# Maxima subtracted on VectorE, sums over tokens on TensorE, logits by two row halves, four product buffers

### What is the reference?

```python
B, L, D, H, K = (8, 256, 128, 16, 31)
b, l, d_model = x.shape
d = d_model // H
avg = jnp.cumsum(x, axis=1) / jnp.arange(1, l + 1, dtype=x.dtype)[None, :, None]
ci = avg.reshape(b, l, H, d).transpose(0, 2, 1, 3).reshape(b * H, l, d)
pc = ci @ W_pe + b_pe
dyn, gate = (pc[..., :K], pc[..., K:])
stt = jnp.broadcast_to(stt_energy, (b, H, 1, K)).reshape(b * H, 1, K)
energy = stt + jax.nn.sigmoid(gate) * dyn
w = jax.nn.softmax(energy, axis=-1)
...
padded = jnp.pad(ci, ((0, 0), (K - 1, 0), (0, 0)))
out = jnp.zeros((b * H, l, d), dtype=x.dtype)
for kk in range(K):
    out = out + w[:, :, kk:kk + 1] * padded[:, kk:kk + l, :]
```

### Which lines change?

VectorE subtracts the maxima, in place in `gated`, and `e_sub` is gone. The sum over tokens of a group is made by TensorE: the normalized rows are multiplied by a matrix of ones from the diagonal on (`up_to`), each tile's matmul also adding its total to all later tokens of the group; VectorE adds what earlier groups left (`carry`, one column) and multiplies by the inverse counts in one operation. For the logits, each of two halves of the array's rows holds eight heads and makes both gate and dynamic logits of these in one matmul, the halves writing to the two banks of a pair; constants are laid out for that. The products go to four buffers, two of which share their place with the expert rows. The orders of VectorE, GpSimd and TensorE follow.

```diff
+        _, io_two = carve(rows_io)
+        _, prod_more = carve(rows_io)
...
-        xb = two("xb", [P, CT, SLOT_W])
+        xb = io_two("xb", [P, CT, SLOT_W])
         send_at = two("send_at", [P, CT], u32)
-        yb = two("yb", [P, CT, C])
+        yb = io_two("yb", [P, CT, C])
...
-        cum = two("cum", [P, GN])
+        carry = two("carry", [P, 1])
         ci = two("ci", [P, GN])
         th = conv_two("th", [P, H, KP])
...
-        e_sub = conv_two("e_sub", [P, H, KP])
         eT = conv_two("eT", [P, 4, GN])
-        prod = prod_two("prod", [P, 4, GN])
+        prod = prod_two("prod", [P, 4, GN]) + prod_more("prod", [P, 4, GN])
...
-        bank = [ctx.enter_context(nc.psum_tensor(f"bank{n}", [P, 512], fp32)) for n in range(8)]
+        pair = [ctx.enter_context(nc.psum_tensor(f"pair{n}", [P, 2, 512], fp32)) for n in range(2)]
+        bank = [t[:, n, :] for t in pair for n in range(2)]
+        bank += [ctx.enter_context(nc.psum_tensor(f"bank{n}", [P, 512], fp32)) for n in range(4, 8)]
...
+
+        def twice(i, q, j):
+
+            return 2 * tile(i, q, j) - SEED
...
-            eng.memset(ones_f[:, :], 1.0)
+            eng.memset(up_to[:, :], 1.0).then_inc(s["rooted"], 1)
+            eng.wait_ge(s["rooted"], 1 + SEED)
+            eng.affine_select(out=up_to[:, 0:P], in_=up_to[:, 0:P], compare_op=ALU.is_ge, fill=0.0,
+                              base=0, pattern=[[1, P]], channel_multiplier=-1)
...
-            def sub(i, q, j):
-
-                eng.wait_ge(s["max_ready"], tile(i, q, j))
-                eng.wait_ge(s["eT_ready"], tile(i, q, j) - 2)
-                eng.tensor_tensor(e_sub[j % 2][:, :, :], gated[j][:, :, :],
-                                  over(running[j % 2][:, :, K - 1], 2, KP), ALU.subtract).then_inc(s["sub_ready"], 1)
...
             scale_shift("z", 0)
             for g in range(-1, NG + 2):
                 old, late, next_ = g - 2 in ALL, g - 1 in ALL, g + 1 in ALL
...
                     scatter(*row(g - 2), 1, range(6, 8))
-                if next_:
-                    sub(*row(g + 1), 0)
                 if old and late and g < NG:
-                    scatter(*row(g - 2), 1, range(4, 6))
-                if next_:
-                    sub(*row(g + 1), 1)
-                if old and late and g < NG:
-                    scatter(*row(g - 2), 1, range(6, 7))
-                if next_:
-                    sub(*row(g + 1), 2)
-                if old and late and g < NG:
-                    scatter(*row(g - 2), 1, range(7, 8))
-                if next_:
-                    sub(*row(g + 1), 3)
+                    scatter(*row(g - 2), 1, range(4, 8))
                 if g + 2 in ALL:
                     scale_shift("z", g + 2)
             settle(B - 1, 1)
...
             def tanh(i, q, j):
-                eng.wait_ge(s["gate_ready"], tile(i, q, j))
+                eng.wait_ge(s["logits_in"], twice(i, q, j))
                 eng.wait_ge(s["gated_ready"], tile(i, q, j) - 2)
-                eng.activation(th[j % 2][:, :, :], bank[j % 2][:, :].rearrange("p (h k) -> p h k", h=H),
+                eng.activation(th[j % 2][:, :, :].rearrange("p (n h) k -> p n (h k)", n=2), pair[j % 2][:, :, HH * KP:],
                                ACT.Tanh, scale=0.5).then_inc(s["tanh_ready"], 1)
...
-                                            over(same_head[:, :], 2, K), ALU.mult))
-                    chain(eng.tensor_tensor(gate_w[:, :, 0:K], over(wpe_sb[:, K:2 * K], 1, H),
-                                            over(same_head[:, :], 2, K), ALU.mult))
+                    chain(eng.tensor_tensor(half_head[:, :], same_head[:, 0:HH], same_head[:, HH:H], ALU.add))
+                    chain(eng.tensor_tensor(part_row[:, :], ident[:, 0:3], ident[:, P // 2:P // 2 + 3], ALU.add))
+                    for part in range(2):
+                        chain(eng.tensor_tensor(logit_w[:, part, :, 0:K], over(wpe_sb[:, K * part:K * (part + 1)], 1, HH),
+                                                over(half_head[:, :], 2, K), ALU.mult))
...
-                    at = 32 * (step - 7)
+                    at = step - 7
+                    flat = [t[:, :, :, :].rearrange("p a h k -> p (a h k)") for t in (bpe_hi, bpe_parts)]
                     chain(eng.tensor_copy(bpe_hi[:, :, :, :], bpe_sb[:, :, :, :]))
-                    chain(eng.tensor_copy(bpe_parts[at:at + 1, :, :, :], bpe_hi[at:at + 1, :, :, :]))
+                    chain(eng.scalar_tensor_tensor(flat[1], flat[0], part_row[:, at:at + 1], flat[1], ALU.mult, ALU.add))
                     chain(eng.tensor_tensor(bpe_sb[:, :, :, :], bpe_sb[:, :, :, :], bpe_hi[:, :, :, :], ALU.subtract))
...
             def means(chain, i, q):
                 p = q % 2
                 eng.wait_ge(s["zT_ready"], grp(i, q))
-                chain(eng.tensor_tensor_scan(cum[p][:, :], ones_f[:, :], bank[7][:, :],
-                                             0.0 if q == 0 else cum[1 - p][:, GN - 1:GN], ALU.mult, ALU.add))
-
-                eng.wait_ge(s["dyn_ready"], tile(i, q, GT - 1) - 2 * GT)
+                past = 0.0 if q == 0 else carry[1 - p][:, 0:1]
+                if q + 1 < GPB:
+                    chain(eng.tensor_scalar(carry[p][:, :], bank[7][:, GN - 1:GN], past, None, ALU.add))
+                eng.wait_ge(s["logits_in"], twice(i, q, GT - 1) - 4 * GT)
                 eng.wait_ge(ci_stored[p], half(i, q, 0, 1) - 16)
-                eng.tensor_tensor(ci[p][:, :], cum[p][:, :], inv_count[:, GN * q:GN * (q + 1)], ALU.mult)\
-                   .then_inc(s["ci_ready"], 1)
+                eng.scalar_tensor_tensor(ci[p][:, :], bank[7][:, :], past, inv_count[:, GN * q:GN * (q + 1)],
+                                         ALU.add, ALU.mult).then_inc(s["ci_ready"], 1)
 
             def gate(i, q, j):
                 eng.wait_ge(s["tanh_ready"], tile(i, q, j))
-                eng.wait_ge(s["dyn_ready"], tile(i, q, j))
-                eng.wait_ge(s["sub_ready"], tile(i, q, j) - GT)
-                eng.scalar_tensor_tensor(gated[j][:, :, :], th[j % 2][:, :, :], 1.0,
-                                         bank[2 + j % 2][:, :].rearrange("p (h k) -> p h k", h=H),
+                eng.wait_ge(s["logits_in"], twice(i, q, j))
+                eng.wait_ge(s["eT_ready"], tile(i, q, j) - GT)
+                halves = [t[:, :, :].rearrange("p (n h) k -> p n (h k)", n=2) for t in (gated[j], th[j % 2])]
+                eng.scalar_tensor_tensor(halves[0], halves[1], 1.0, pair[j % 2][:, :, 0:HH * KP],
                                          ALU.add, ALU.mult).then_inc(s["gated_ready"], 1)
 
             def biggest(i, q, j):
 
 
                 eng.wait_ge(s["gated_ready"], tile(i, q, j))
-                eng.wait_ge(s["sub_ready"], tile(i, q, j) - 2)
                 eng.tensor_tensor_scan(running[j % 2][:, :, :].rearrange("p h k -> p (h k)"),
                                        stt_step[:, :, :].rearrange("p h k -> p (h k)"),
                                        gated[j][:, :, :].rearrange("p h k -> p (h k)"),
                                        0.0, ALU.add, ALU.max).then_inc(s["max_ready"], 1)
+
+            def sub(i, q, j):
+                eng.wait_ge(s["max_ready"], tile(i, q, j))
+                eng.tensor_tensor(gated[j][:, :, :], gated[j][:, :, :],
+                                  over(running[j % 2][:, :, K - 1], 2, KP), ALU.subtract).then_inc(s["sub_ready"], 1)
 
             def product(i, q, o):
                 p, g, odd = q % 2, o // 2, o % 2
@@ -1191,8 +1190,8 @@
                     eng.wait_ge(taps_loaded[p], half(i, q, 0, 8))
                     eng.wait_ge(s["exp_ready"], tile(i, q, GT - 1))
 
-                eng.wait_ge(s["prod_added"], eighth(i, q, o) - 2)
-                eng.tensor_tensor(prod[odd][:, :, :], taps[p][:, odd:D:2, g:g + GN],
+                eng.wait_ge(s["prod_added"], eighth(i, q, o) - 4)
+                eng.tensor_tensor(prod[o % 4][:, :, :], taps[p][:, odd:D:2, g:g + GN],
                                   over(eT[p][:, g, :], 1, 4), ALU.mult).then_inc(s["prod_ready"], 1)
 
             def invert(i, q):
@@ -1246,22 +1245,27 @@
                     route_moments(chain, *row(g - 1), 1)
                 if next_:
                     gate(*row(g + 1), 1)
+                    sub(*row(g + 1), 0)
                 if now:
                     product(*row(g), 3)
                 if next_:
                     biggest(*row(g + 1), 1)
                     gate(*row(g + 1), 2)
+                    sub(*row(g + 1), 1)
                 if now:
                     product(*row(g), 4)
                 if next_:
                     biggest(*row(g + 1), 2)
                     gate(*row(g + 1), 3)
+                    sub(*row(g + 1), 2)
                 if now:
                     product(*row(g), 5)
                 if next_:
                     biggest(*row(g + 1), 3)
                 if now:
                     invert(*row(g))
+                if next_:
```

(68 more changed lines are left out.)

### What did one profiled run look like?

How to read it: one execution, slowest core, us unless ns; L and a number is a source line. 1 busy time by engine, 2 the same in 40 slices (tenths; PEclk the granted TensorE clock), 3 DMA queues, 4 the chain that set the end, 5 groups by cost and what they waited for, 6 DMA issues and landing times. The chain is left out here.

```text
span 1011.3 us, 15729 instructions
## 1 busy us (share of the span) xinstructions
PE 780.9 (77%) x5256; PEld 618.3 (61%) x5264; DVE 654.9 (65%) x1544; ACT 320.9 (32%) x688; POOL 634.8 (63%) x508
## 2 busy tenths in 40 slices
PE   4767562499999993687887878768681599999993
PEld 3656451499999993332443434334241599999993
DVE  4777776457555542589999999999872245555541
ACT  1322110244444441313423324232221344444440
POOL 5236777168777775214566777677555468777874
PEclk9977555699999997779787977888765699999997
DMA  9993121245444434540422505144103244444434
GB/s 201 222 219 91 58 66 55 69 71 96 88 85 83 84 30 87 114 94 0 105 73 60 117 14 115 37 90 98 40 26 99 64 85 85 85 83 83 85 32 104
DMA packets 106242, 85.87 MB, mean 85 GB/s; under 512 B 12544, under 2 KB 89728, under 8 KB 106112
## 3 DMA queue, kind: packets, MB, share of 16 engines
q1 hardware_dynamic: 79040, 66.02, 27.7%
q0 software_dynamic: 27136, 19.02, 14.0%
HBM read 47.72 MB, written 39.39 MB: 86 GB/s over the span
## 5 line engine op out<-in xcount | busy, mean ns | idle before, releaser
L558 POOL DMA_INDIRECT resid<-yb,send_at x160 | 251.4, 1571 | 91.9 <-DVE yb L1073 48.5
L1393 PE MATMUL bank<-xbT_hi,w_lo 128*128 128x256 f32 x640 | 195.3, 305 | 5.1 <-DVE xbT_lo L1054 4.9
L1395 PE MATMUL bank<-xbT_hi,w_hi 128*128 128x256 f32 x640 | 181.8, 284 | 0.0
L1394 PE MATMUL bank<-xbT_lo,w_hi 128*128 128x256 f32 x640 | 181.7, 284 | 0.0
L1063 DVE TENSOR_TENSOR hid<-silu_g,bank 128x512 f32<-128x512 f32 x160 | 109.9, 687 | 93.4 <-PE bank L1395 66.8
L1195 DVE TENSOR_TENSOR arena_w<-taps,arena 128x2048 f32<-128x2048 f32 x64 | 156.8, 2453 | 10.1 <-PE bank L1535 4.9
L1418 PE MATMUL bank<-w_sb,hid 128*128 128x128 f32 x1280 | 155.6, 275 | 0.0
L729 ACT ACTIVATE silu_g<-bank 128x512 f32<-128x512 f32 x160 | 94.1, 588 | 177.1 <-PE bank L1395 177.0
L1418 PEld LDWEIGHTS bank<-w_sb,hid 128*128 128x128 f32 x1280 | 149.8, 192 | 0.0
L520 POOL DMA_INDIRECT slots<-xf,scatter_at x64 | 102.4, 1600 | 59.5 <-DVE scatter_at L1046 38.2
L1393 PEld LDWEIGHTS bank<-xbT_hi,w_lo 128*128 128x128 f32 x640 | 122.9, 192 | 7.3 <-DVE xbT_lo L1054 5.7
(11 more groups left out here) (172 smaller groups left out, 1237.7 us busy)
## 6 DMA issues: line engine op xcount, KB each, us to landing
taps<-ci_pad SPq DMA_DIRECT2D x56, 257.5 KB, 5.7
slots<-arena_w SPq DMA_DIRECT2D x16, 650.0 KB, 13.0
xb<-slots SPq DMA_DIRECT2D x16, 650.0 KB, 6.7
w_sb<-w12T SPq DMA_DIRECT2D x16, 512.0 KB, 3.9
w_sb<-w3T SPq DMA_DIRECT2D x16, 256.0 KB, 4.3
resid<-X SPq DMA_DIRECT2D x16, 256.0 KB, 2.3
resid<-yb,send_at POOLq DMA_INDIRECT x160, 3.3
taps<-ci_pad SPq DMA_DIRECT2D x8, 257.0 KB, 8.0
```

The costliest lines, as they stand in the source:

```text
L558: eng.indirect_dma_start(resid[r], bass.IndirectOffsetOnAxis(send_at[b][:, t:t + 1], 0), yb[b][:, t, :], None, compute_op=ALU.add).then_in ...
L1393: eng.matmul(to, ws[1], xs[0], start=True, stop=False)
L1394: eng.matmul(to, ws[0], xs[1], start=False, stop=False)
L1395: return eng.matmul(to, ws[0], xs[0], start=False, stop=True)
```

### What were the times without the change?

| | us |
|---|---|
| median of 3 runs | 1015.4 |
| lowest and highest | 1014.66, 1021.26 |
| the profiled execution, its own time | 1013.07 |
| its span in the profile | 1011.3 |
| PE busy in the span | 780.9 |
| DVE busy | 654.9 |
| POOL busy | 634.8 |
| ACT busy | 320.9 |

### What was predicted before the run?

VectorE was taken to set the pace: -0.9 us of work, -0.5 us of idle time and +0.2 us for token sums gave -1.2 us a group, about -9 us over eight groups, hence 1006 us (range 996 to 1018).

### Did it help?

About level: a run takes 0.37% more time than it did.

The changed kernel takes 1019.42 us (median of 20 executions, 1015.43 to 1024.76), the kernel before 1014.98 us in as many (1009.36 to 1021.26): ratio 1.0037, 95% interval 1.0020 to 1.0055, slightly slower. The profiled execution took 1016.58 us and its span is 1014.4 us, so it is one of the quicker ones.

What follows compares the result with a forecast made beforehand.

Steps and rivals of the forecast that it cites:

- the three cases that were given chances: Whole kernel's time: faster by over 1% (chance 0.45), within 1% (0.44), slower by over 1% (0.11).
- subtractions: On VectorE: four added subtractions of 128x512 a group, at 0.692 us each, add 2.8 us.
- the 128x4 operation on the mean: On VectorE: averaging 1.26 us against its twin's 0.17, it gives back about 1.1 us a group without GpSimd's subtraction.
- products: On VectorE: averaging 2.474 us against a shortest of 2.28, eight of them give back up to 1.5 us a group.
- -0.9: Net change in VectorE's work, in us a group: 2.8 + 0.17 - 1.27 - 1.1 - 1.5.
- quicker logits (two row halves side by side) and four product buffers may remove 0.5: VectorE's idle time of 2.3 us a group: these two parts of the change may remove 0.5 us of it.
- slower case: GpSimd still slows VectorE, subtractions paid in full, counts late at the low clock: +1.7 and +1 us a group, about 1034 us.
- the charge of 0.2 us a group for the token sums: TensorE's token sums, estimated at 1.9 us, stand ahead of the counts VectorE needs; charged at 0.2 us a group.
- First and last groups, bound by latency, I take as even: First and last groups of the block: bound by latency, taken as neither gaining nor losing time.

### Why was the prediction wrong?

The forecast was 1006 us (996 to 1018) by way of a VectorE that has less to do; 1019.42 us was measured, slower than before by 0.37%. The changed kernel has less to do on VectorE, as forecast, but its waits grow by more than that saves. The outcome lies in the middle one of the three cases that were given chances (within 1%, 0.44), and yet outside the stated range.

**The main cause.** The convolution works on groups of four tiles. TensorE gets the logits of the first three tiles done sooner, and then waits 3.4 to 6.5 us, in the six steady groups, for VectorE's gate of the second tile; in the kernel before it waited at most 2.2 us there. In that wait or right behind it the granted clock falls from 1.00 to 0.50. The 32 small matmuls next in TensorE's list, which sum the weights of each head, take 7.0 us for 3.6 to 4.1. The transposes and exponentials of the weights come later by that, and ScalarE's exponential for the expert choice stands behind them. VectorE waits for it 7.2 us between 470 and 680 us where it had waited 1.3. Four matmuls that nobody reads, put into TensorE's wait, take that wait of VectorE away and bring the kernel to 1009.3 us, 10 us below the changed kernel; the same four right behind TensorE's wait give 1023.6 us. Logits over all 128 rows again give 1013.3 us. So the part of the change that saves TensorE's time costs more than it saves.

The low clock is not new. The kernel before has it too, behind those 32 matmuls, and its mean granted clock from 470 to 680 us is 0.82, for 0.80 in the changed kernel. With the four unread matmuls behind TensorE's wait the mean is 0.89, and the kernel slower still; with them in the wait it is 0.85, and the kernel is the quickest of all. What matters is which work meets the low clock, and who waits for that work.

The Trainium skill, TensorE: Matmul & The Clock Gate, section "HAM oscillation — how this bites in real kernels", says that a TensorE which waits between bursts is throttled again, so that each burst starts slow. This case agrees: from 652 to 656 us the granted clock is still 1.00, and 0.50 once the wait is over at 658.6 us.

**What of VectorE's work was right.** The steps held: subtractions 0.67 us each for 0.69 assumed; the 128x4 operation on the mean back from 1.26 us on average to 0.17; products from 2.47 to 2.28 us. That GpSimd's subtraction had been slowing the products is shown by putting it back: 19 of them then average 2.67 us, and the kernel took 1022.9 us. A group of the kernel before takes 43.04 us, not the 42 of the forecast. VectorE's busy time a group went from 198.44 / 210 x 43.04 = 40.67 to 188.50 / 210 x 44.0 = 39.5 us, that is -1.2 us where -0.9 was forecast. The Trainium skill, GPSIMD Engine Reference, section "1. Specifications", has the SBUF interfaces of GpSimd and VectorE as shared, with contention for VectorE's instructions with two inputs in SBUF or in a two-port mode. The products with two such inputs agree: in the kernel before one of them took 2.80 us beside a subtraction on GpSimd, for 2.28 alone.

**The step that failed** is "quicker logits (two row halves side by side) and four product buffers may remove 0.5" us of VectorE's idle time a group. That idle time went from 43.04 - 40.67 = 2.4 to 44.0 - 39.5 = 4.5 us instead, 2.1 us more. The prediction took TensorE for an engine with time to spare, whose speed doesn't depend on how it is spent. It took the clock into account only in its slower case, and there as a given low clock at the counts, not as something that the change itself would bring on elsewhere. The buffers did their part: with two of them the kernel took 1026.5 us.

**The term that was mis-sized** is the charge of 0.2 us a group for the token sums. They were estimated at 1.9 us a group and take 2.4 at the full clock, and VectorE waits 0.8 us for the counts in each of five groups. More than that, in the first three groups, while the pipeline fills, they meet the low clock and take 4.2 to 4.6 us where the transposes had taken 0.6 to 1.1. With the scan back on VectorE alone the kernel took 1013.9 us, and the third group's means were ready 5.3 us sooner, of which 1.4 us come from ahead of the convolution. "First and last groups, bound by latency, I take as even" came nearly true as a whole, the changed kernel is 0.8 and 0.9 us quicker there, but by luck: a loss on the sums that it didn't name against gains of the other parts. Putting back the logits alone gains 6.1 us, the scan alone 5.5, though the whole change lost only 4.4 us; the subtraction put back loses 3.5 us and the two buffers 7.

**The slower case that was named** (GpSimd slows VectorE as before, subtractions paid in full, 1034 us) did not come about; slower it was, but by another way. Its sum is off as well: 2.7 us a group over eight groups on 1015.4 us gives 1037 us.

What stays open: VectorE's longer wait for normalized rows, 6.9 us for 3.1 between 470 and 680 us, stayed at 5.8 to 7.0 us in every experiment and has no cause shown. No kernel had both the scan back and the wait filled, so whether the two gains add up isn't known. Shortening the wait itself, by an earlier gate of the second tile, wasn't tried either.

### What carries over to other kernels?

Before work is taken off TensorE, look at where in its list the saved time will lie. If it becomes one longer wait in front of a dense burst, the granted clock can fall there, and the burst can take twice as long, as here (7.0 us for 3.6); a few unread matmuls in the wait show in one run whether that is so. The mean clock of a stretch doesn't show it: look at what runs while the clock is low. Judge a move of work off GpSimd by what it does to VectorE's neighbours as well: their durations, compared with their shortest, show how much was being lost.

### What was not expected of the hardware?

- Waits of TensorE of 3.4 to 6.5 us cost more than 4 us of added matmuls in the same place: 41.6 us a group with them, 44.0 without.
- The clock came back sooner with other work behind the fall. Four matmuls of 128x512 put there took 4.1 to 5.7 us, against 3.7 us in the wait, and the head sums behind them ran at full speed (3.64 us). Without the four the clock stayed at 0.50 for 13 us, over the head sums and the transposes behind them.
- A full list did not keep the clock up: with the wait filled, it fell from 1.00 to 0.50 between 607 and 611 us while TensorE was busy all the time with matmuls of 16 columns.
- The four fp32 matmul records of 64x512 on the two halves of the rows took 1.13 us together at the full clock, where the two of one 128x512 matmul took 1.02 to 1.13: the halves run side by side.
- A VectorE operation of 128x4 took about 1.53 us in each of the four groups from 470 to 680 us where a GpSimd subtraction of 128x512 ran beside it, and 0.17 us in the fifth, where none did.
